# Post-norm attention layer with rotary halves swapped by ScalarE instead of a third projection, and layer-norm outputs made by GpSimd

## The chip, the core and the metric

One core of one Trainium2 chip runs the whole kernel. The metric is the device time of one execution in microseconds (us), taken as the median of several runs.

## The reference

The input x is 8 batches of 512 tokens by 128 channels. A step is an attention layer with 16 heads, a residual and a layer norm, and then a linear layer on block-quantised values, a residual and a second layer norm:

```
q_lat, k_lat, v_lat = x @ Wq_down, x @ Wk_down, x @ Wv_down      # 128 -> 16 heads x 64
q = concat(q_lat @ Wq_up_c, rope(q_lat @ Wq_up_e))               # 4 + 4 columns a head
k = concat(k_lat @ Wk_up_c, rope(k_lat @ Wk_up_e))
v = v_lat @ Wv_up                                                # 8 columns a head
rope(x): x * cos + rot(x) * sin, with rot swapping neighbours: (-x2, x1)
y = softmax(causal(q @ k.T / sqrt(8))) @ v
x = layernorm(x + y @ Wc)
x = layernorm(x + dequant(fp6_blocks_of_32(x)) @ dequant(fp6(weight)).T + bias)
```

## The kernel before, in words

The down and up projections are fused into one 128-column weight each at the start: `w_cer` holds three of them. Kind 0 (projC) gives the plain columns of q and k, kind 1 (projE) the columns that are rotated, kind 2 (projR) the same columns with neighbours exchanged, so that the rotation is projE times cos plus projR times sin, element by element. The result of a product is a 128 x 512 bank: rows 0 to 63 are q, rows 64 to 127 are k, and a row is one column of one head over 512 tokens.

So that bf16 products keep the accuracy of float32, every such bank is split into three bf16 parts (high, middle, rest: `c_parts`, `e_parts`). The parts are written to DRAM as rows (`q_rows`, `k_rows`; L365 to L379) and read back ("placed", L381 to L401) in `q_stack` and `k_stack`, where a head has its 72 rows of products of parts. One write of rows is one transfer for q and three for k.

The work is 32 groups of 4 heads, n = 4b + g: batch step b has groups g = 0 to 3, and a group has 11 slots s. Each engine has its own program, written slot by slot by hand (L158, `all_steps`, steps b from -1 to 8), and the engines are held together by semaphores alone. In group n TensorE makes:

- the query scores of group n + 2 (`query_scores`, L553, six tiles in two banks `sq_ps`), of which VectorE takes the row maxima (`query_max`, L882). A tile may be written when the maximum of the tile two before it is taken.
- the key scores of group n (`key_scores`, L584, ten tiles in two banks `sk_ps`), of which ScalarE makes exponentials (L795) into `probs`, GpSimd clearing the diagonal blocks (affine selects, L1210, L1219, L1223). They wait for a row of maxima: GpSimd splits the maxima of group n + 1 in slot 0 (`max_parts`, L1186 to L1202), TensorE transposes them in slot 3 (the use "mT"), ScalarE copies them in slot 4 (`maxT`, L739), and SyncE sends them to `q_stack` (L425), where the next group's slot 0 needs them.
- the weighted values of group n - 1 (`weigh_values`, L608) in `o_ps`.
- the uses of one more bank, `misc`, which change hands in a fixed order (`misc_uses`, L61). TensorE waits for the release of the use before (`use_before`, L128).

For the batch two steps ahead, projE stands in group 0, slot 7, and VectorE multiplies it by cos in slot 8 (`e_cos`, L943). projC stands in group 1, slot 7. projR stands in group 2, slot 1; ScalarE copies it (`r_sb`, L726), GpSimd multiplies it by sin (`e_sin`, L1258), adds (`e_rot`, L1264), and the split follows: ScalarE `e_parts` high (L772), GpSimd `e_rest` in slot 9 (L1269), and in the next step ScalarE's middle part (L776) and GpSimd's rest (L1237), after which SyncE writes the rows (`write_rotary`, L376) and, when both writes have landed, places the first half of the heads (L392). That half is wanted in group 2 of the step.

For the batch one step behind, group 1 has the output projection ("attn", L540), the first residual and its statistics (VectorE, L950, L816). GpSimd makes the standard deviation, a negated mean and a shift (`scale_and_shift`, L1170), ScalarE makes x1 from them in four pieces in slots 0 to 3 of group 2 (L758), and VectorE quantises it from slot 4 of group 2 to slot 7 of group 3 (amax L959 to t_q L1014). For the batch two steps behind, group 0 has the linear layer ("ffn", L549), the second residual (L928) and statistics, and group 1 the output pieces `out_sb` on ScalarE (L747).

Before the steps, `first_parts` (L831) makes the parts of batches 0 and 1 in the same way in the banks that are still free, and ScalarE's queue writes the rotary rows of batch 0 (L710). After them the last batch runs in halves.

## Time and profile before

| | us |
|---|---|
| median of 3 runs | 414.56 |
| lowest and highest | 412.45, 417.53 |
| the profiled execution | 412.58 |
| its span, first to last instruction | 411.1 |

The granted clock of TensorE was 0.936 of full speed over the span, and 1.00 in the steps from 72.5 us to 387 us. The span holds the start (to about 34 us), the steps 0 to 7 and the last batch's tail. A row of a timeline or a group gives the engine, the line of the kernel, the operation, the tile written and the tile read with their sizes.

### The profile page before, as it was taken

How to read it: one execution, taken by the hardware profiler on the slowest of the kernel's cores; microseconds unless marked ns; L12 is line 12 of the kernel's file. 1: busy time of each engine (PE TensorE's matmuls, PEld its weight loads, DVE VectorE, ACT ScalarE, POOL GpSimd, SP SyncE). 2: the span in 40 equal slices, each digit the busy share in tenths (PEclk: the TensorE clock that was granted, in tenths of full speed). 3: DMA queues.
4: the chain of work that ended last, by engine and by line, in shares of the span. 5: the costliest groups of instructions: out<-in, count | busy, mean ns of one | idle time of the engine just before them, and what ended most of it. 6: DMA issues, size and time to landing. Idle time of an engine off the chain costs nothing.

```text
span 411.1 us, 8103 instructions
## 1 busy us (share of the span) xinstructions
PE 362.3 (88%) x2829; PEld 189.3 (46%) x2869; DVE 315.7 (77%) x541; ACT 250.5 (61%) x497; POOL 209.9 (51%) x394
## 2 busy tenths in 40 slices
PE   8815997999999999999999999999999999987642
PEld 5412443455544554455455544554455444542422
DVE  3665774667799878978897889788978798859485
ACT  1220174766786678667867786677777676768400
POOL 9700133534385648564856467645855435445313
PEclk9865598999999999999999999999999999999956
DMA  8278347513751365336532654267405710001000
GB/s 237 57 174 192 105 93 182 117 53 87 177 126 54 79 169 125 85 78 148 118 85 83 168 118 104 54 158 149 108 28 138 171 31 27 3 4 53 2 26 26
DMA packets 31704, 40.99 MB, mean 100 GB/s; under 512 B 4128, under 2 KB 28064, under 8 KB 29504
## 3 DMA queue, kind: packets, MB, share of 16 engines
q1 hardware_dynamic: 30832, 39.69, 40.2%
q10 hardware_dynamic: 832, 0.79, 0.8%
q8 instruction: 23, 0.38, 0.4%
q14 instruction: 17, 0.14, 0.1%
HBM read 25.40 MB, written 14.68 MB: 97 GB/s over the span
## 4 chain that ended last, share of the span: by engine, by line
PE 50%; DVE 29%; DMA 6%; issue 6%; ACT 5%; POOL 2%; ACTq 1%; SPq 0%; POOLq 0%; DVEq 0%
DVE neg_max L897 13%; PE o_ps L625 12%; PE sq_ps L575 12%; PE sk_ps L600 9%; PE sq_ps L579 4%; PE misc L517 4%; DMA q_stack<-maxT 3%; PE misc L549 2%; ACT x L758 2%; DMA k_rows<-e_parts 2%; ACT probs L795 1%; DVE r_even L1001 1%; PE misc L540 1%; DMA q_stack<-q_rows 1%; DVE amax L959 1%
## 5 line engine op out<-in xcount | busy, mean ns | idle before, releaser
L897 DVE TENSOR_REDUCE neg_max<-sq_ps 128x2 f32<-128x1024 f32 (+2 forms) x192 | 195.2, 1038 | 57.8 <-PE sq_ps L579 56.6
L795 ACT ACTIVATE probs<-sk_ps 128x512 f32<-128x512 f32 x320 | 183.2, 595 | 66.2 <-PE sk_ps L600 62.1
L575 PE MATMUL sq_ps<-k_stack,q_stack 72*128 72x512 bf16 (+3 forms) x512 | 119.1, 313 | 10.5 <-DVE neg_max L897 6.1
L600 PE MATMUL sk_ps<-q_stack,k_stack 128*128 128x128 bf16 (+3 forms) x494 | 109.4, 299 | 9.2 <-ACT probs L795 5.5
L1210 POOL TENSOR_SCALAR_AFFINE_SELECT probs<-probs 128x512 f32<-128x512 f32 x64 | 45.3, 708 | 111.3 <-ACT probs L795 111.3
L625 PE MATMUL o_ps<-probs,v_aug 128*32 128x512 f32 (+3 forms) x1024 | 89.3, 445 | 1.3 <-POOL probs L1210 0.2
L575 PEld LDWEIGHTS sq_ps<-k_stack,q_stack 72*128 72x128 bf16 x512 | 46.9, 100 | 74.0 <-issue 29.4
L579 PE MATMUL sq_ps<-neg_mask,ident_bf 128*128 128x128 bf16 (+2 forms) x330 | 80.2, 243 | 0.0
L600 PEld LDWEIGHTS sk_ps<-q_stack,k_stack 128*128 128x128 bf16 x512 | 42.4, 97 | 49.6 <-ACT probs L795 18.8
L579 PEld LDWEIGHTS sq_ps<-neg_mask,ident_bf 128*128 128x128 bf16 x352 | 35.6, 101 | 5.6 <-issue 0.3
L625 PEld LDWEIGHTS o_ps<-probs,v_aug 128*32 128x32 f32 x1024 | 22.4, 108 | 26.3 <-issue 20.5
L1160 POOL TENSOR_SCALAR max_parts<-neg_max 128x16 bf16<-128x16 f32 x32 | 6.6, 205 | 53.4 <-DVE neg_max L897 53.4
L739 ACT ACTIVATE maxT<-misc 48x128 bf16<-48x128 bf16 x32 | 8.6, 267 | 22.8 <-PE misc L525 22.8
L1219 POOL TENSOR_SCALAR_AFFINE_SELECT probs<-probs 128x512 f32<-128x512 f32 x32 | 20.5, 640 | 0.7 <-ACT probs L795 0.7
L1223 POOL TENSOR_SCALAR_AFFINE_SELECT probs<-probs 128x512 f32<-128x512 f32 x32 | 20.7, 648 | 0.0
L517 PE MATMUL misc<-xT,w_cer 128*128 128x512 f32 x36 | 19.4, 620 | 0.0
L747 ACT ACTIVATE out_sb<-r,shift,rstd 128x128 f32<-128x128 f32 x28 | 13.4, 488 | 8.0 <-POOL shift L1177 8.0
L758 ACT ACTIVATE x<-r,shift,rstd 128x128 f32<-128x128 f32 x28 | 13.6, 486 | 4.5 <-POOL shift L1177 4.5
L1167 POOL TENSOR_TENSOR rstd<-var_eps,neg_half 128x4 f32<-128x4 f32 x14 | 14.2, 1017 | 1.2
L820 DVE BATCH_NORM_STATS2 stats<-r 128x6 f32<-128x128 f32 x56 | 12.2, 281 | 0.5
L789 ACT ACTIVATE o_sb<-o_ps 128x512 f32<-128x512 f32 x16 | 9.6, 597 | 4.9 <-PE o_ps L625 4.2
L525 PEld LDWEIGHTS misc<-ident_bf,max_parts 128*48 128x48 bf16 x32 | 3.2, 99 | 19.6 <-issue 19.6
(158 smaller groups left out, 404.5 us busy)
## 6 DMA issues: line engine op xcount, KB each, us to landing
k_stack<-k_rows SPq DMA_DIRECT2D x15, 576.0 KB
q_stack<-q_rows SPq DMA_DIRECT2D x45, 192.0 KB
k_rows<-c_parts SPq DMA_DIRECT2D x24, 192.0 KB, 3.3
k_rows<-e_parts SPq DMA_DIRECT2D x21, 192.0 KB, 3.2
xT<-in_xT_dram SPq DMA_DIRECT2D x8, 256.0 KB, 2.7
x_res<-in_x_dram SPq DMA_DIRECT2D x8, 256.0 KB, 3.0
out_dram<-out_sb SPq DMA_DIRECT2D x7, 256.0 KB, 3.7
probs<-in_downT_dram SPq DMA_DIRECT2D x3, 512.0 KB, 5.9
```

What stands on the lines that cost most here:

```text
L517: mm = pe.matmul(misc[:], w_cer[:, kind, :], xT[par][:], start=True, stop=True)
L575: pe.matmul(bank[:, i * width:(i + 1) * width], q[0:STACK, h, qb * P:(qb + 1) * P], k[0:STACK, h, 0:width], start=(i == 0), stop=False, sk ...
L579: mm = pe.matmul(diag, ident_bf[:], neg_mask[:, 0:nh, :], start=False, stop=True, skip_group_check=True)
L600: mm = pe.matmul(ps_t[:, col:col + T - kb * P], k[:, h, kb * P:(kb + 1) * P], q[:, h, kb * P:T], start=True, stop=True, skip_group_check=True)
L625: mm = pe.matmul(o_ps[VW * j:VW * (j + 1), q0:q1], v_aug[par][:, kb, HG * g + j, :], p_t, start=(s == 0 and g % 2 == 0), stop=(s == 6 and ...
L758: ins = nc.scalar.activation(x1[:, t, :], r1[:, t, :], ACT.Identity, bias=shift[0][:, t:t + 1], scale=rstd[0][:, t:t + 1])
L795: nc.scalar.activation(probs[g % 2][:, s // 2, half:half + T], sk_ps[s % 2][:], ACT.Exp, scale=SCALE).then_inc(exp_ready, 1)
L897: nc.vector.tensor_reduce(dst, src, AX.X, ALU.max, negate=True).then_inc(sq_taken, 1)
L1167: nc.gpsimd.tensor_tensor(rstd[i][:], var_eps[i][:], neg_half[:], ALU.pow) \
L1210: nc.gpsimd.affine_select(out=d, in_=d, compare_op=ALU.is_ge, fill=0.0, base=0, pattern=[[0, 2], [0, 2], [1, P]], channel_multiplier=-1) \
L1219: nc.gpsimd.affine_select(out=d, in_=d, compare_op=ALU.is_ge, fill=0.0, base=0, pattern=[[0, HG], [1, P]], channel_multiplier=-1) \
L1223: nc.gpsimd.affine_select(out=d, in_=d, compare_op=ALU.is_ge, fill=0.0, base=0, pattern=[[0, HG], [1, P]], channel_multiplier=-1) \
```

## The change

The third product goes. The columns of the rotary weight are stored in another order (all even columns of q and k, then all odd ones), so that the partner of row r is row r + 64 or r - 64. ScalarE copies the bank of projE with its halves swapped into `e_swap`, two copies of 64 rows, and projE takes the place of projR in group 2, slot 1. projR's copy goes. VectorE's product with cos moves from group 0, slot 8, to group 2, slot 3, and waits for both copies. The transposition of the maxima in group 2 moves from slot 3 to slot 5, its copy and transfer with it. `e_rest` moves from group 2, slot 9, to group 3, slot 1.

With that order, the rows of q and of k lie in four pieces of 32 partitions, so the rotary rows are written in eight transfers of half the size instead of four. For batch 0, four of the eight go on ScalarE's queue and four on SyncE's, behind the plain rows. The cos and sin tables are loaded in two transfers.

The negated mean and the shift go. GpSimd makes x1 and `out_sb` with (x - mean) * rstd, four operations of 128 x 128 each: `out_sb` in group 1, slot 3, and x1 in group 2, slot 0. ScalarE's eight pieces go.

The core of the diff (context and renamings are cut):

```diff
@@ misc_uses
-            (0, 7, "projE"), (0, 10, "oT"),
+            (0, 10, "oT"),
             (1, 1, "yT"), (1, 3, "mT"), (1, 5, "attn"), (1, 7, "projC"),
-            (2, 1, "projR"), (2, 3, "mT"),
+            (2, 1, "projE"), (2, 5, "mT"),
@@ sync
+            for two in range(2):
+                sp.dma_start(rotary_sb[64 * two:64 * (two + 1), :, :].rearrange("p k t -> p (k t)"),
+                             rotary.rearrange("(sf two h) k t -> two sf h (k t)", two=2, h=H)[two]) \
+                  .then_inc(w_loaded["rotary"], 16)
...
+            def write_rotary_half(par, two):
+
+                row = DE + 2 * two
+                sp.dma_start(row_view(q_rows[par], row, 2), e_half(par, 0, two)).then_inc(e_written, 16)
+                for j in range(PARTS):
+                    sp.dma_start(row_view(k_rows[par][:, j], row, 2), e_half(par, 1, two)).then_inc(e_written, 16)
@@ tensor
-                for kind, what in ((1, "projE"), (2, "projR"), (0, "projC")):
-                    pe.matmul(first_banks[i][kind], w_cer[:, kind, :], xT[i][:], start=True, stop=True) \
+                for kind, what in ((1, "projE"), (0, "projC")):
+                    pe.matmul(first_banks[i][kind][:], w_ce[:, kind, :], xT[i][:], start=True, stop=True) \
@@ scalar
+            def swap_halves(bank):
+
+                nc.scalar.activation(e_swap[0:64, :], bank[64:128, :], ACT.Copy)
+                nc.scalar.activation(e_swap[64:128, :], bank[0:64, :], ACT.Copy).then_inc(e_swapped, 1)
...
+            nc.scalar.activation(w_ce[:, 1, :].rearrange("p (two sf h) -> p sf two h", two=2, h=H),
+                                 misc[:, C:2 * C].rearrange("p (sf two h) -> p sf two h", two=2, h=H), ACT.Copy) \
...
+                act.wait_ge(bank_ready["projE"], i + 1)
+                reached(act, e_sin_ready, i)
+                swap_halves(first_banks[i][1])
...
                         if (g, s) == (2, 2) and is_later(b + 2):
-                            act.wait_ge(bank_ready["projR"], b + 3)
-                            reached(act, e_sin_ready, b)
-                            nc.scalar.activation(r_sb[:], misc[:], ACT.Copy).then_inc(bank_taken["projR"], 1)
+                            act.wait_ge(bank_ready["projE"], b + 3)
+                            reached(act, e_sin_ready, b + 2)
+                            swap_halves(misc)
...
-                            ins = nc.scalar.activation(out_sb[:, t, :], r2[:, t, :], ACT.Identity,
-                                                       bias=shift[1][:, t:t + 1], scale=rstd[1][:, t:t + 1])
...
-                            ins = nc.scalar.activation(x1[:, t, :], r1[:, t, :], ACT.Identity,
-                                                       bias=shift[0][:, t:t + 1], scale=rstd[0][:, t:t + 1])
@@ vector
-                dve.wait_ge(bank_ready["projE"], i + 1)
+                dve.wait_ge(e_swapped, i + 1)
...
-                        if (g, s) == (0, 8) and is_later(b + 2):
-                            dve.wait_ge(bank_ready["projE"], b + 3)
+                        if (g, s) == (2, 3) and is_later(b + 2):
+                            dve.wait_ge(e_swapped, b + 3)
@@ gpsimd
+            def normalise(i, dst, src, count, ready):
+
+                pool.wait_ge(ln_rstd[i], count)
+                for t in range(TB):
+                    ins = nc.gpsimd.tensor_scalar(dst[:, t, :], src[:, t, :], mean_var[i][:, t, 0:1],
+                                                  rstd[i][:, t:t + 1], ALU.subtract, ALU.mult)
+                ins.then_inc(ready, 1)
...
+                        if (g, s) == (1, 3) and is_batch(b - 2):
+                            pool.wait_ge(out_free, b - 1)
+                            normalise(1, out_sb, r2, b - 1, out_ready)
...
+                        if (g, s) == (2, 0) and is_inner(b - 1):
+                            reached(pool, t_q_ready, b - 1)
+                            normalise(0, x1, r1, b, x1_ready)
...
-                                pool.wait_ge(bank_taken["projR"], cnt)
+                                pool.wait_ge(e_swapped, cnt)
...
-                            if (g, s) == (2, 9):
+                            if (g, s) == (3, 1):
                                 pool.wait_ge(e_hi_ready, cnt)
```

## Rows read from the trace of the kernel before

**Rows 1.** The page of the profile: busy time by engine; the chain by engine.

```profile
PE 362.3 (88%) x2829; PEld 189.3 (46%) x2869; DVE 315.7 (77%) x541; ACT 250.5 (61%) x497; POOL 209.9 (51%) x394
...
PE 50%; DVE 29%; DMA 6%; issue 6%; ACT 5%; POOL 2%; ACTq 1%; SPq 0%; POOLq 0%; DVEq 0%
```

**Rows 2.** Windows of the steps: engines' busy us with counts, clock, DMA share, GB/s.

```profile
260.65:271.74 11.09, 10.95 (x98) 6.27 (x102) 8.50 (x17) 7.11 (x13) 7.12 (x14) 1.00 0.31 76
...
282.47:303.41 20.94, 20.05 (x168) 9.86 (x174) 19.47 (x28) 16.25 (x33) 14.43 (x24) 1.00 0.45 100
303.41:314.30 10.89, 10.35 (x96) 5.84 (x100) 8.31 (x16) 7.00 (x13) 6.93 (x13) 1.00 0.31 75
...
324.68:345.03 20.35, 19.23 (x167) 9.48 (x172) 18.83 (x28) 14.09 (x29) 9.28 (x20) 1.00 0.27 62
```

**Rows 3.** The chain that ended last, in order of time: start, us, what.

```profile
11.16 2.08 PE sk_ps L483 x2
...
14.63 0.70 DVE e_sin L837
...
199.77 0.60 ACT r_sb L726
...
217.06 0.40 PE sq_ps L575 x4
```

**Rows 4.** Timeline of VectorE (DVE), steps 3 and 4: start, us, engine, line.

```profile
200.43 0.96 DVE L897 TENSOR_REDUCE neg_max<-sq_ps 128x2 f32<-128x768 f32 x1 [0.57 <-PE sq_ps L579]
201.65 0.69 DVE L959 TENSOR_REDUCE amax<-x 128x16 f32<-128x512 f32 x1 [0.25 <-ACT x L758]
202.37 0.57 DVE L962 TENSOR_SCALAR mx_scale<-amax 128x16 f32<-128x16 f32 x1
...
211.03 1.03 DVE L1001 SCALAR_TENSOR_TENSOR r_even<-pow,t_q 128x512 f32<-128x512 f32 x1
...
224.23 0.69 DVE L928 TENSOR_TENSOR r<-misc,x1b 128x512 f32<-128x512 f32 x1
...
226.26 1.19 DVE L897 TENSOR_REDUCE neg_max<-sq_ps 128x2 f32<-128x1024 f32 x1
227.37 0.68 DVE L943 TENSOR_TENSOR e_cos<-misc,rotary_sb 128x512 f32<-128x512 f32 x1
```

**Rows 5.** Timeline of TensorE (PE), steps 3 and 4.

```profile
196.57 0.38 PE L600 MATMUL sk_ps<-q_stack,k_stack 128*128 128x512 bf16 x1 [0.16 <-ACT probs L795]
...
225.90 1.08 PE L517 MATMUL misc<-xT,w_cer 128*128 128x512 f32 x2
...
227.70 0.39 PE L575 MATMUL sq_ps<-k_stack,q_stack 72*128 72x128 bf16 x4
```

**Rows 6.** Timeline of GpSimd (POOL), the start and step 3.

```profile
1.37 0.29 POOL L1132 TENSOR_SCALAR_AFFINE_SELECT ident<-ident 128x128 f32<-128x128 f32 x1 [0.24 <-POOL ident_bf L1129]
...
199.51 0.64 POOL L1219 TENSOR_SCALAR_AFFINE_SELECT probs<-probs 128x512 f32<-128x512 f32 x1
...
204.22 1.79 POOL L1264 TENSOR_TENSOR e_rot<-e_cos,e_sin 128x512 f32<-128x512 f32 x1
```

**Rows 7.** Timeline of SyncE's queue (SPq), steps 1, 3 and 4.

```profile
101.36 0.35 SPq L385 DMA_DIRECT2D k_stack<-k_rows  x1
...
186.29 0.34 SPq L385 DMA_DIRECT2D k_stack<-k_rows  x1
...
223.58 0.63 SPq L367 DMA_DIRECT2D q_rows<-e_parts  x1
224.25 2.23 SPq L369 DMA_DIRECT2D k_rows<-e_parts  x3
```

**Rows 8.** The chain in steps 0 and 1: waits for a row of maxima.

```profile
61.63 6.99 DMA q_stack<-maxT
...
105.08 5.91 DMA q_stack<-maxT
```

**Rows 9.** Timeline of VectorE, step 7: amax, and what it waited for.

```profile
370.52 0.69 DVE L959 TENSOR_REDUCE amax<-x 128x16 f32<-128x512 f32 x1 [3.57 <-ACT x L758]
```

More of the change, by code:

```diff
@@ L54 @@
 HALF = H // 2
-ROW_WRITES = 1 + PARTS
+C_WRITES = 1 + PARTS
+E_WRITES = 2 * (1 + PARTS)
 HALF_READS = PARTS + 1
@@ L110, in use_count @@
     n = GROUPS * b + g
-    return {"projC": b + 3, "projE": b + 3, "projR": b + 3, "v": b + 2,
+    return {"projC": b + 3, "projE": b + 3, "v": b + 2,
             "yT": b, "attn": b, "xqT": b - 1 + (g == 3), "ffn": b - 1 + (g == 3), "mT": n + 2, "oT": 2 * b + g // 2}[what]
@@ L120, in use_happens @@
         return is_group(n - 1)
-    if what in ("projC", "projE", "projR"):
+    if what in ("projC", "projE"):
         return is_later(b + 2)
@@ L204, in build @@
         rstd = [sb(f"rstd{i}", [P, TB]) for i in range(2)]
-        neg_mean = [sb(f"neg_mean{i}", [P, TB]) for i in range(2)]
-        shift = [sb(f"shift{i}", [P, TB]) for i in range(2)]
         amax = sb("amax", [P, TB * NQ])
@@ L251, in build @@
         mT_ps = misc[0:PARTS * HG * TB, 0:P // 2].bitcast(BF16)
-        uses = ["projC", "projE", "projR", "v", "yT", "attn", "xqT", "ffn", "mT", "oT"]
+        uses = ["projC", "projE", "v", "yT", "attn", "xqT", "ffn", "mT", "oT"]
         bank_ready = {u: sem(f"{u}_ready") for u in uses}
@@ L302, in build @@
         ln_rstd = [sem(f"ln{i}_rstd") for i in (1, 2)]
-        neg_mean_ready = [sem(f"ln{i}_neg_mean") for i in (1, 2)]
-        shift_ready = [sem(f"ln{i}_shift") for i in (1, 2)]
         x1_ready = sem("x1_ready")
@@ L331, in build, with row_view, e_half @@
         settled = sem("settled")
-        def row_view(rows, row):
-            return rows[:, row:row + DE, :].rearrange("i d (h t) -> (d h) i t", t=T)
-        def q_dst(par, row):
-            return row_view(q_rows[par], row)
-        def k_dst(par, row, i):
-            return row_view(k_rows[par][:, i], row)
+        def row_view(rows, row, count):
+            return rows[:, row:row + count, :].rearrange("i d (h t) -> (d h) i t", t=T)
+        def e_half(par, s, two):
+            p0 = 64 * two + 32 * s
+            return e_parts[par][p0:p0 + 32, :, :]
         block = ctx.enter_context(nc.Block())
@@ L363, in _ @@
             sp.dma_start(bias_sb[:], ffn_b.partition_broadcast(P)).then_inc(w_loaded["late"], 16)
-            def write_rows(par, parts, row, written):
-                sp.dma_start(q_dst(par, row), parts[0:64, :, :]).then_inc(written, 16)
-                for i in range(PARTS):
-                    sp.dma_start(k_dst(par, row, i), parts[64:128, :, :]).then_inc(written, 16)
             def write_plain(b, par):
@@ L378, in write_rotary @@
                 settle(sp, settled)
-                write_rows(par, e_parts[par], DE, e_written)
+                for two in range(2):
+                    write_rotary_half(par, two)
+            def write_rotary_half(par, two):
+                row = DE + 2 * two
+                sp.dma_start(row_view(q_rows[par], row, 2), e_half(par, 0, two)).then_inc(e_written, 16)
+                for j in range(PARTS):
+                    sp.dma_start(row_view(k_rows[par][:, j], row, 2), e_half(par, 1, two)).then_inc(e_written, 16)
             def place_heads(par, h0, h1, placed):
@@ L445, in _ @@
             write_plain(0, 0)
-            sp.wait_ge(c_written, 16 * ROW_WRITES)
-            sp.wait_ge(e_written, 16 * ROW_WRITES)
+            sp.wait_ge(e_parts_ready, 1)
+            write_rotary_half(0, 1)
+            sp.wait_ge(c_written, 16 * C_WRITES)
+            sp.wait_ge(e_written, 16 * E_WRITES)
             place_heads(0, 0, HG, quarter_placed)
@@ L501, in _ @@
             pe.transpose(misc[:, 0:C], xq[:, 0:C], ident[:]).then_inc(ffn_wT_ready, 1)
-            for what in ("projC", "projE", "projR"):
+            for what in ("projC", "projE"):
                 pe.wait_ge(bank_taken[what], 2)
@@ L513, in use_misc @@
                     pe.wait_ge(bank_taken[before[0]], before[1])
-                if what in ("projC", "projE", "projR"):
-                    kind = ("projC", "projE", "projR").index(what)
+                if what in ("projC", "projE"):
+                    kind = ("projC", "projE").index(what)
                     pe.wait_ge(xT_loaded, 16 * (b + 3))
-                    mm = pe.matmul(misc[:], w_cer[:, kind, :], xT[par][:], start=True, stop=True)
+                    mm = pe.matmul(misc[:], w_ce[:, kind, :], xT[par][:], start=True, stop=True)
                 elif what == "v":
@@ L1016, in step @@
                             query_max(n + 2, g, s // 2)
-            dve.wait_ge(w_loaded["rotary"], 16)
+            dve.wait_ge(w_loaded["rotary"], 16 * 2)
             first_parts(0)
```

75 lines of the change are left out of this document (26 added, 49 removed).

## The prediction

> **What bounds the kernel now.** I read the page first [rows 1]: TensorE is busy 88% of a span of 411.1 us, VectorE 77%, and the chain of waits gives TensorE half and VectorE 29%. A share over the whole span does not say where either of them is late, so I went on to the chain in order of time. It repeats every 42.76 us (303.41 less 260.65 in [rows 2]), one batch of four groups, and it changes hands twice in a batch. In groups 0 and 1 it runs down TensorE. In group 2 it goes from the rotary product to ScalarE's copy of it (199.77), through the x1 pieces on ScalarE to VectorE's amax, and then stays on VectorE until TensorE can write the last query tile of group 3 at 217.06 [rows 3]. So two stretches must be priced apart: some 22 us where TensorE ends last, and from about 201 to 217 us where VectorE does.
>
> The kernel holds its own test of what the rotary products are worth. Batch step 5 (from 260.65) makes all three products for a later batch; step 6 (from 303.41) makes none, as no batch is left. Group 0 took 11.09 us with projE and 10.89 us without it, and groups 2 and 3 together 20.94 us with projR, its copy and the e pieces and 20.35 us with none of them [rows 2].
>
> **The change part by part.**
>
> *The product removed, in group 0.* A product takes TensorE 0.91 us in the chain (its two records span 1.08 us [rows 5]). The change leaves slot 7 of group 0 empty and puts projE where projR was (group 2, slot 1), so TensorE's 0.91 us goes from group 0 alone. What is late next? The tile of slot 10 (227.70 [rows 5]) may be written only when the maximum of slot 7 is taken. That maximum stands behind the feed-forward sum and its statistics on VectorE: 224.23, then the maximum from 226.26 for 1.19 us [rows 4], so 227.5. Without the product TensorE is there at 226.8 and waits. The gain is 0.2 us, which is just what 11.09 against 10.89 shows. Six steps by 0.91 us would be 5.5 us; some 1 us is left of it.
>
> *e_cos moved, to group 2.* The 0.6 us that e_cos holds VectorE (227.37 to the next at 227.97 [rows 4]) leave group 0, where VectorE has idle time later, so that is worth nothing. It now stands before the maximum of slot 3 in group 2 and waits for both half copies. ScalarE starts on the product at 199.77 [rows 3]. One copy is 0.60 us, and two in a row run 0.5 apart, each over 512 columns whatever its partitions, so they are done at 200.87. e_cos then runs 200.9 to 201.5, the maximum that began at 200.43 begins at 201.5, and amax at 202.4 instead of 201.65 [rows 4]: **+0.75 us**. Nothing leaves VectorE between there and 217.06, so it goes into the step whole. Bounds: 0.35 (if the copies of 64 rows take half) and 1.0.
>
> *Layer norms on GpSimd.* A 128x128 operation of GpSimd took 0.29 us [rows 6]; the nearest other, 128x512, is 0.64, and I bound the new one by 0.25 and 0.6. Behind max_parts, which ends at 199.56 (the select at 199.51 follows it), four of them give x1 at 200.7, or 202.0 at the dear end, both before the 202.4 at which VectorE now wants it. GpSimd's later work slides by 1.1 us less the 0.4 us it idled: e_rot, 204.22 for 1.79 us [rows 6], ends about 0.6 us later, ScalarE's copy of it and one exponential behind it too, and the next group's first key tile with them. That lies within the 0.75 us by which VectorE is late anyhow. At 0.6 us each it would stick out by some 1 us a step. The four normalisations of out_sb fall between two selects. ScalarE is relieved of eight pieces, but it ends last at nothing in the steady steps except x1, so that relief pays only in the last two steps. There VectorE stood 3.57 us idle for x1 [rows 9]: the two small operations that made the shift go (0.5 us), and pieces in a row instead of between exponentials give a little. I take -0.3 and -0.5 us for steps 6 and 7, bounds -2.5 and +0.5 for both.
>
> *Contention.* r_even took 1.03 us (r_odd, the same shape, 0.68 us) while a select ran, and mx_scale 0.57 us for 16 columns, again beside a select [rows 4]. More GpSimd work, with e_rest now in group 3 beside r_odd and r_even, may add such waits. I take 0, bounds 0 and 0.8 us a step for five steps. The Trainium skill (SBUF — State Buffer, "Who interferes with whom") says that a VectorE instruction with two SBUF inputs and a GpSimd one that reads SBUF exclude each other, whoever is second waiting for the whole of the first. The two rows agree with that; by it the e_rest of 1.3 us beside r_odd would cost up to 0.7 us a step, 421 becoming 424, which is near my upper bound.
>
> *Rotary rows written in eight transfers instead of four.* SyncE issued the four in 0.63 and 2.23 us, and the next ones waited for them to land [rows 7]. No row has a 96-row piece. Nearest rows: 0.34 us (a placing transfer) and 0.65 us (a whole one), so the eight take 2.6 to 5.2 us; half as many rows in each lets me take 0.5 each, 4.0 us. Against 2.87 us that is **1.1 us later**, bounds -0.2 and 2.3. The Trainium skill (SBUF — State Buffer, "Door 1: The DMA port swizzle") has 32 partitions as fast as 64, so the bytes would not move slower; that leaves the issue alone. Behind these writes stands the placing, and behind that the row of maxima without which group 2 can't start. In step 0 TensorE waited for it (61.63 for 6.99 us), in step 1 it came just in time (105.08 for 5.91 us) [rows 8], 9.6 us after the placing was issued at 101.36. In step 3 the placing went out at 186.29 [rows 7] and the key tile at 196.57 [rows 5], 10.3 us on. So there is some 0.5 us of cover (0 to 0.8): steps 0 and 1 lose 1.1 us each, steps 2 to 5 lose 1.1 - 0.5 = 0.6 us, in which the 0.2 us of group 0 is already spent.
>
> *The start.* e_sin ran at 14.63 us, after projR; projE was done at 13.24 [rows 3]. Now two copies end at 14.4, e_cos and e_sin (0.7 each) at 15.8, where e_sin ended at 15.3: +0.4 us; with more transfers behind it I take 0.6, bounds 0 and 1.5.
>
> *mT of group 2* goes from slot 3 to slot 5; its row has until slot 0 of group 3, some 4 us, with a queue that is otherwise empty there, and the write of the c pieces behind it on SyncE is not wanted before the next step. Nothing; 1 us a step if it comes late.
>
> **Sum.** Start 0.6; step 0: 1.1; step 1: 1.1 + 0.75; steps 2 to 5: 4 x (0.75 + 0.6) = 5.4; steps 6 and 7: -0.8. Together +8.2 us on the profiled execution's 412.58 us (411.1 us of span and 1.5 around it): 420.7. That execution lies 2.0 us under the median of the runs, 414.56, so against the median it would be 422.7; I say 421 us, 1.6% over the median.
>
> **The rivals.**
> *A. The transfers are dear* (0.65 us each, so 2.3 us later). For: 0.34 us for placings of far more bytes says that the size of a transfer is not what sets its issue, and the form of these row writes stays. Against: the placings are also whole rows. Steps 0 and 1 lose 2.3, steps 2 to 5 lose 1.8: 0.6 + 2.3 + 3.05 + 10.2 - 0.8 = +15.4, 428 to 430 us.
> *B. The transfers cost nothing* (0.36 us each). Then the 0.2 us of group 0 stays: 0.5 + 0 + 0.75 + 4 x 0.55 - 0.8 = +2.7 us, 416 to 417 us.
> *C. Faster: the idle time in front of amax takes e_cos.* VectorE idles 0.57 us before the maximum at 200.43 and 0.25 before amax [rows 4], and 0.5 before the maximum ahead of them. If ScalarE, rid of the x1 pieces, and TensorE, rid of a product, reach the swap 0.8 us earlier, e_cos lies in that idle time and x1, ready by 200.7, lets amax start at 201.4. Each step then gains 0.25 + 0.2 us, the last two 2.5 together, the transfers costing nothing: -4 to -5 us, 409 us. It decides by whether the swap ends before 200.1. Against: TensorE's order up to that product is unchanged.
> *D. GpSimd's new operations cost 0.6 us or collide.* e_rot, and with it the next group, comes 1 us later a step, five steps on top of the forecast: 426 us.
>
> **How the numbers follow.** Forecast 0.38, A 0.25, B 0.19, C 0.06, D 0.12. The range is 413 to 430 us: B below, most of A and D above. About 2% (8.3 us, so under 406.3 or over 422.9) is what a measurement of this kernel can tell from no change. Faster by over 2% needs a mechanism better than C, whose own estimate is 409: 0.05. Slower by over 2% takes A, most of D and a fifth of the forecast: 0.42. Within: 0.53.
>
> **What would show it.** In a steady step amax begins some 0.75 us later after the start of group 2, with e_cos and the maximum packed in front of it; group 0 is 0.2 us shorter or as long; a wait of the first key tile of group 2 for the row of maxima appears, as large as the eight issues exceed 3.4 us. Four GpSimd pieces are near 0.3 us each. It is wrong if groups 2 and 3 together stay at 20.9 us, or if group 0 loses 0.9 us, or if e_rot and not VectorE leads the next group.

## The result, and the profile after the change

The changed kernel takes 431.75 us (median of 4 runs, 429.95 to 434.5), the kernel before, on the same chip, 414.13 us (4 runs). The ratio is 1.042, 95% interval 1.033 to 1.051: 4.2% slower where the forecast of 421 us had 1.6%, and above the range of 413 to 430. Medians here and below are of all executions of a kernel, while ratios leave out executions in a slower state that any kernel can fall into. The profiled execution took 429.95 us with a span of 427.9 us, 16.8 us more than before.

The page after, busy time and chain by engine, to be held against [rows 1]:

```profile
PE 366.9 (86%) x2853; PEld 188.1 (44%) x2853; DVE 322.1 (75%) x541; ACT 237.7 (56%) x452; POOL 249.1 (58%) x422
...
PE 49%; DVE 25%; DMA 7%; POOL 7%; ACT 5%; issue 4%; SPq 1%; ACTq 1%; POOLq 0%; DVEq 0%
```

GpSimd works 39 us more than before and ScalarE 13 us less. GpSimd's share of the chain has gone from 2% to 7%, VectorE's has fallen from 29% to 25%. That is a first sign against the forecast, in which the lead stayed with VectorE.

Where the time went is read from one steady step of each kernel, cut at the start of each group (step 4: before from 217.82 us, after from 229.42 us). Windows of the kernel before, groups 0 to 3:

```profile
217.82:228.91 11.09, 10.94 (x94) 6.27 (x94) 8.50 (x18) 7.18 (x14) 7.13 (x14) 1.00 0.32 79
228.91:239.64 10.73, 10.52 (x89) 5.88 (x91) 8.67 (x20) 8.13 (x18) 4.55 (x12) 1.00 0.70 168
239.64:250.37 10.73, 10.29 (x82) 4.88 (x82) 9.29 (x13) 9.20 (x20) 9.14 (x15) 1.00 0.54 114
250.37:260.58 10.21, 9.77 (x84) 4.98 (x84) 10.18 (x16) 7.06 (x15) 5.29 (x10) 1.00 0.37 92
```

Windows of the changed kernel, the same four groups:

```profile
229.42:240.30 10.88, 10.49 (x93) 5.83 (x92) 8.30 (x17) 7.25 (x14) 7.23 (x13) 1.00 0.35 85
240.30:251.03 10.73, 10.73 (x91) 5.88 (x90) 8.27 (x19) 6.86 (x14) 7.49 (x15) 1.00 0.71 160
251.03:264.52 13.49, 10.43 (x84) 4.89 (x83) 11.56 (x15) 8.50 (x17) 11.11 (x16) 1.00 0.58 116
264.52:274.43 9.91, 9.83 (x86) 4.98 (x85) 9.65 (x15) 6.76 (x15) 6.02 (x10) 1.00 0.23 63
```

The first number of a row is its length. Group 0 is 0.2 us shorter, group 1 the same, group 2 is 2.76 us longer and group 3 is 0.3 us shorter: +2.25 us a step, all of it in group 2, at a full granted clock. In group 2 TensorE is busy for 10.43 of 13.49 us: it waits. GpSimd is busy for 11.11.

What GpSimd does there: its timeline in the changed kernel, group 2 of step 4.

```profile
253.71 3.15 POOL L1167 TENSOR_SCALAR x<-r,mean_var,rstd 128x128 f32<-128x128 f32 x4
256.81 0.65 POOL L1210 TENSOR_SCALAR_AFFINE_SELECT probs<-probs 128x512 f32<-128x512 f32 x1
...
259.75 1.70 POOL L1255 TENSOR_TENSOR e_sin<-e_swap,rotary_sb 128x512 f32<-128x512 f32 x1
261.53 1.39 POOL L1261 TENSOR_TENSOR e_rot<-e_cos,e_sin 128x512 f32<-128x512 f32 x1
```

and its groups of instructions by line, over the whole run (busy us and mean ns of one; the idle time before them):

```profile
L1167 POOL TENSOR_SCALAR x<-r,mean_var,rstd 128x128 f32<-128x128 f32 x28 | 22.0, 798 | 0.0
L1167 POOL TENSOR_SCALAR out_sb<-r,mean_var,rstd 128x128 f32<-128x128 f32 x28 | 22.0, 797 | 0.2 <-POOL rstd L1160 0.2
```

A piece takes 0.80 us, not the 0.29 us of the select that the forecast went by [rows 6], and not the 0.6 us of its dear end. Four are 3.15 us, and from then on GpSimd has no gap until e_rot ends at 262.9, 11.9 us after the start of the group. In the kernel before it ended 9.1 us after it. ScalarE's queue stands still for it, and TensorE behind that. Timelines of ScalarE and TensorE in the changed kernel:

```profile
262.95 0.63 ACT L767 ACTIVATE e_parts<-e_rot 128x512 bf16<-128x512 f32 x1 [2.48 <-POOL e_rot L1261]
263.49 1.74 ACT L790 ACTIVATE probs<-sk_ps 128x512 f32<-128x512 f32 x3
```

```profile
264.21 0.38 PE L606 MATMUL sk_ps<-q_stack,k_stack 128*128 128x512 bf16 x1 [1.64 <-ACT probs L790]
```

An exponential behind the copy of e_rot on ScalarE holds a bank that the first key tile of the next group needs. That is the sign that the prediction named for being wrong: e_rot, not VectorE, leads group 3.

VectorE is late too, by what the forecast had it late, and a little more. Its timeline in the changed kernel:

```profile
255.15 0.69 DVE L936 TENSOR_TENSOR e_cos<-misc,rotary_sb 128x512 f32<-128x512 f32 x1 [1.13 <-ACT e_swap L704]
...
256.89 0.69 DVE L952 TENSOR_REDUCE amax<-x 128x16 f32<-128x512 f32 x1 [0.19 <-POOL x L1167]
```

amax begins 5.86 us after the start of the group, where it was 4.77 before (244.41, in the group from 239.64): 1.09 us later, against the 0.75 us of the forecast.

The rest of the 16.8 us lies at the start and in the early steps: the start and step 0 lose 1.6 us, step 1 loses 4.66 us, step 2 loses 3.06, steps 3 to 5 the 2.25 each, and all behind them 0.7. (Steps 1, 2 and 3 start at 90.53, 132.30 and 175.06 us before, and at 92.16, 138.59 and 184.41 us after.)

### The profile page after: what moved, and what is told of

It is laid out like the page before. It is cut to its first block, busy times and chain, and to the rows that moved or that the text cites. A ratio compares the mean times of both kernels' runs of the same rounds, so it can differ in the third digit from the quotient of the medians.

```text
span 427.9 us, 8108 instructions
## 1 busy us (share of the span) xinstructions
PE 366.9 (86%) x2853; PEld 188.1 (44%) x2853; DVE 322.1 (75%) x541; ACT 237.7 (56%) x452; POOL 249.1 (58%) x422
## 4 chain that ended last, share of the span: by engine, by line
PE 49%; DVE 25%; DMA 7%; POOL 7%; ACT 5%; issue 4%; SPq 1%; ACTq 1%; POOLq 0%; DVEq 0%
PE o_ps L631 12%; PE sq_ps L581 12%; PE sk_ps L606 11%; DVE neg_max L890 9%; DMA q_stack<-maxT 5%; PE sq_ps L585 4%; DMA rotary_sb<-in_rotary_dram 3%; POOL x L1167 2%; PE misc L523 2%; ACT probs L790 2%; DVE stats L815 2%; PE misc L555 2%; PE misc L526 1%; DVE mx_scale L955 1%; POOL e_sin L1255 1%
## 5 line engine op out<-in xcount | busy, mean ns | idle before, releaser
L606 PE MATMUL sk_ps<-q_stack,k_stack 128*128 128x512 bf16 (+3 forms) x512 | 116.0, 304 | 15.3 <-ACT probs L790 9.4
L585 PE MATMUL sq_ps<-neg_mask,ident_bf 128*128 128x128 bf16 (+2 forms) x352 | 89.3, 254 | 0.0
L1167 POOL TENSOR_SCALAR out_sb<-r,mean_var,rstd 128x128 f32<-128x128 f32 x28 | 22.0, 797 | 0.2 <-POOL rstd L1160 0.2
L1167 POOL TENSOR_SCALAR x<-r,mean_var,rstd 128x128 f32<-128x128 f32 x28 | 22.0, 798 | 0.0
L523 PE MATMUL misc<-xT,w_ce 128*128 128x512 f32 x24 | 13.9, 661 | 0.0
L1153 POOL TENSOR_SCALAR max_parts<-max_rest 128x16 bf16<-128x16 f32 x32 | 8.4, 262 | 6.3 <-POOL max_rest L1186 6.3
```

What stands on the lines that cost most here:

```text
L523: mm = pe.matmul(misc[:], w_ce[:, kind, :], xT[par][:], start=True, stop=True)
L585: mm = pe.matmul(diag, ident_bf[:], neg_mask[:, 0:nh, :], start=False, stop=True, skip_group_check=True)
L606: mm = pe.matmul(ps_t[:, col:col + T - kb * P], k[:, h, kb * P:(kb + 1) * P], q[:, h, kb * P:T], start=True, stop=True, skip_group_check=True)
L1167: ins = nc.gpsimd.tensor_scalar(dst[:, t, :], src[:, t, :], mean_var[i][:, t, 0:1], rstd[i][:, t:t + 1], ALU.subtract, ALU.mult)
```

## The experiments

The kernel before ran beside each kernel on the same chip (medians 414.0 to 415.5 us), and ratios are against it. The theories: **G**, GpSimd's dear pieces; **V**, e_cos and the two copies in the stretch where VectorE ends last; **T**, the eight transfers.

### Both norms back on ScalarE

The changed kernel with the pieces, the negated mean and the shift as before. The edit, and the same for x1:

```diff
-                            normalise(1, out_sb, r2, b - 1, out_ready)
+                            ins = nc.scalar.activation(out_sb[:, t, :], r2[:, t, :], ACT.Identity,
+                                                       bias=shift[1][:, t:t + 1], scale=rstd[1][:, t:t + 1])
```

> The changed kernel, with the outputs of both layer norms made by ScalarE again; the swap stays. Theory G (GpSimd's pieces take 0.80 us each, so its queue in group 2 is what ends last): groups 2 and 3 fall from 23.4 us to about 21.7 us (20.94 before, and 0.75 for the product with cos), 418 to 421 us in all. Theory V (the product with cos behind both half copies is most of it): groups 2 and 3 stay above 22.5 us, 425 us or more. Theory T (eight transfers): the waits for the row of maxima stay, and the time too, above 427 us.

Measured: 421.78 us, ratio 1.020 (1.014 to 1.026). That is nearest to Theory G, 0.8 us above its 418 to 421. So some 10 us of the 17.6 come from the norms, and the swap with its eight transfers costs 8. Half of these 8 us lie in step 1, which took 45.89 us where before took 41.77. Two windows of this kernel, groups 2 and 3 of step 4:

```profile
246.49:257.95 11.46, 10.35 (x83) 4.82 (x83) 9.71 (x14) 9.89 (x21) 8.38 (x14) 1.00 0.41 92
257.95:268.69 10.74, 9.85 (x85) 4.90 (x84) 10.71 (x16) 7.12 (x15) 6.60 (x10) 1.00 0.40 106
```

22.20 us, where before took 20.94. VectorE leads again, and two terms make the 1.26. Its timeline:

```profile
250.60 0.69 DVE L961 TENSOR_TENSOR e_cos<-misc,rotary_sb 128x512 f32<-128x512 f32 x1 [1.13 <-ACT e_swap L708]
...
252.08 0.68 DVE L977 TENSOR_REDUCE amax<-x 128x16 f32<-128x512 f32 x1
...
263.89 1.12 DVE L1027 SCALAR_TENSOR_TENSOR r_even<-pow,r_even 128x512 f32<-128x512 f32 x1
```

amax comes 5.59 us after the group's start, 0.82 later than before (forecast 0.75). The second r_even takes 1.12 us where it took 0.68: GpSimd's e_rest, which the change moved into group 3 (261.83 for 1.58 us), has pushed a select into its time. That is 0.44 us of contention, read from the timelines; no run moved e_rest alone in this kernel.

### Only x1 back on ScalarE

```diff
-                            normalise(0, x1, r1, b, x1_ready)
+                            ins = nc.scalar.activation(x1[:, t, :], r1[:, t, :], ACT.Identity,
+                                                       bias=shift[0][:, t:t + 1], scale=rstd[0][:, t:t + 1])
```

> As the first, but only x1 goes back to ScalarE; out_sb stays on GpSimd (group 1). Theory G, sharpened: group 1 of the changed kernel is no longer than before (10.73 us), so the four pieces of out_sb cost nothing and the time equals that of the first run within 1 us. Rival: GpSimd's load as a whole counts, then it lies half way between the first run and the changed kernel.

Measured: 421.74 us, ratio 1.021 (1.013 to 1.029), the same as with both back. The four pieces of out_sb on GpSimd cost as much there (3.2 us of its time) and nothing in the kernel: in group 1 of the changed kernel GpSimd is busy for 7.49 us of 10.73. The whole loss of the norms is x1's, in group 2.

### The norms alone, and with e_rest late

The kernel before with both norms on GpSimd, its three products kept.

> The kernel before with nothing but both layer norms' outputs on GpSimd. Theory G: x1 some 1 us later and e_rot some 2.4 us later in a step, about 2 us a step in five steps, 423 to 427 us. Theory V or T: 414 to 417 us, as the kernel before.

Measured: 433.06 us, ratio 1.043 (1.035 to 1.052). That misses the 423 to 427: this half of the change costs as much as the whole. The next run moved e_rest to group 3, to see whether its wait on GpSimd was the reason:

```diff
-                            if (g, s) == (2, 9):
+                            if (g, s) == (3, 1):
                                 pool.wait_ge(e_hi_ready, cnt)
```

> The kernel before with both norms on GpSimd, as in the run with the norms alone (433.1), but with e_rest in group 3, slot 1, where the change puts it, instead of group 2, slot 9. Theory Q (e_rest, waiting on GpSimd for ScalarE's copy of the late e_rot, holds up the selects behind it; that stall is why the norms alone cost as much as the whole change): 426 to 429 us, and the stretch at half clock at the end of group 2 goes. Rival K (the first key tile of group 3 waits for e_rot through ScalarE alone, and the place of e_rest is nothing): 432 to 434 us, the half clock stays.

Measured: 432.48 us, ratio 1.044 (1.035 to 1.053): the place of e_rest is nothing. Its windows show why the parts do not add up. Groups 2 and 3 of step 3, then of step 4:

```profile
204.41:218.10 13.69, 10.46 (x83) 4.89 (x82) 11.17 (x15) 7.97 (x16) 11.10 (x16) 0.98 0.53 118
218.10:229.35 11.25, 11.17 (x85) 5.20 (x84) 8.96 (x14) 6.71 (x14) 5.16 (x10) 0.87 0.14 39
...
251.18:264.66 13.48, 10.24 (x83) 4.88 (x83) 10.95 (x14) 7.93 (x16) 11.11 (x16) 1.00 0.53 114
264.66:274.58 9.92, 9.83 (x86) 4.99 (x85) 9.66 (x15) 6.77 (x15) 6.03 (x10) 1.00 0.21 64
```

In step 4 the two groups take 13.48 and 9.92 us, 23.40 together, which is what the whole change takes in them (13.49 and 9.91). When e_rot ends last, the swap's 0.82 us on VectorE lies hidden beside it; the swap adds nothing there, and saves its 0.2 us in group 0. In step 3 the granted clock behind the wait is 0.87 in the mean and the same group takes 11.25 us: 1.33 us more. Step 5 has such a stretch too, the profiled execution of the whole change has none in steps 2 to 5. One execution of this kernel took 426.6 us at a mean granted clock of 0.946, the other three 432.3 to 432.8 us at 0.911 to 0.919. How often each kernel meets such a stretch was not measured, so medians this close do not rank the norms alone against the whole change.

### The eight transfers alone

The kernel before with its rotary rows written in eight transfers, as the change writes them.

```diff
-                write_rows(par, e_parts[par], DE, e_written)
+                for two in range(2):
+                    write_rotary_half(par, two)
```

> The kernel before with nothing but the rotary rows written in eight transfers instead of four. Theory T: the row of maxima is late in steps 0, 1 and 2 and by a little in the later ones, 419 us or more. Theories G and V: 0.7 us later in steps 0 and 1 and next to nothing after, 414 to 416 us.

Measured: 413.34 us, ratio 0.998 (0.994 to 1.002, 10 runs). Theory T is out for the transfers alone. In step 0 of the changed kernel the eight were issued in 3.56 us (0.36, 1.38, 0.43 and 1.39), 0.44 each in the mean; the four took 2.87 us in the rows of the forecast and 2.57 us in most other steps.

### What makes a GpSimd piece 0.80 us

```diff
-                    ins = nc.gpsimd.tensor_scalar(dst[:, t, :], src[:, t, :], mean_var[i][:, t, 0:1],
-                                                  rstd[i][:, t:t + 1], ALU.subtract, ALU.mult)
+                    ins = nc.gpsimd.tensor_scalar(dst[:, t, :], src[:, t, :], 0.0,
+                                                  1.0, ALU.subtract, ALU.mult)
```

> The changed kernel, but GpSimd's eight pieces take the constants 0 and 1 in place of the mean and the deviation of each partition, so they copy r1 and r2: the normalisation of both layer norms is left out of the values. Theory P (the 0.80 us of a piece is the price of the operands read from each partition): pieces of 0.30 us or little more, GpSimd's queue in group 2 gets 2 us shorter, the e_rot of a steady step ends near 10 us after the start of group 2 instead of 11.8, and the kernel takes 420 to 424 us, as the versions with x1 on ScalarE (421.7). Theory R (0.80 us is what a tensor_scalar over 128x128 f32 costs on GpSimd whatever its scalars): pieces of 0.75 to 0.85 us and 430 to 433 us.

Its groups of instructions by line:

```profile
L1167 POOL TENSOR_SCALAR x<-r 128x128 f32<-128x128 f32 x28 | 17.4, 645 | 0.0
```

Measured: 426.06 us, ratio 1.033 (1.027 to 1.039). Neither figure that was named: a piece takes 0.645 us with constants, so 0.15 us of the 0.80 is the operands read from each partition, and 0.65 us is the operation itself over 128 columns, more than twice a select of that size. The four take 2.48 us instead of 3.15, and e_rot ends 10.95 us after the start of group 2 (step 4) instead of 11.9. The step hardly follows: it takes 44.93 us instead of 45.01. Group 2 is 0.94 us shorter and group 3 0.84 us longer, for now VectorE ends last. Its timeline in this run:

```profile
255.79 0.68 DVE L952 TENSOR_REDUCE amax<-x 128x16 f32<-128x512 f32 x1
256.50 1.19 DVE L955 TENSOR_SCALAR mx_scale<-amax 128x16 f32<-128x16 f32 x1
...
258.97 1.06 DVE L961 TENSOR_TENSOR t_q<-x,mx_inv 128x512 f32<-128x512 f32 x1
```

amax begins 5.59 us after the start of the group, as with the norms on ScalarE. But mx_scale takes 1.19 us beside GpSimd's c_parts (256.50 to 257.66), and t_q 1.06 us beside its e_sin (from 258.22 for 1.26), where with the norms on ScalarE they took 0.48 and 0.68. That is 1.09 us of VectorE's time, and 43.83 + 1.09 = 44.92 us is the step. So x1 on GpSimd costs in a further way: it pushes GpSimd's later operations beside VectorE's. The median is 5.7 us lower, the profiled executions differ by only 1.3 us (428.65 against 429.95), and where the rest went these traces do not show.

### The swap out of group 2

The changed kernel with its norms on ScalarE, and the product, copies and e_cos in group 0:

```diff
-            (0, 10, "oT"),
+            (0, 7, "projE"), (0, 10, "oT"),
...
-            (2, 1, "projE"), (2, 5, "mT"),
+            (2, 3, "mT"),
...
-                        if (g, s) == (2, 2) and is_later(b + 2):
+                        if (g, s) == (0, 8) and is_later(b + 2):
```

> The changed kernel with both norms on ScalarE (421.8), and the product, both half copies and e_cos moved back from group 2 to group 0, slots 7 and 8; mT of group 2 back in slot 3, e_rest back in slot 9. Nothing of the rotation but e_sin, e_rot and e_rest is then left in group 2. Theory V (the swap costs only by its place: e_cos behind two copies in the stretch where VectorE ends last): amax is back at 4.8 us or less after the start of group 2, a steady step takes 42.5 to 42.8 us, the kernel 411 to 415 us, the +1 us of the start left. Rival S (ScalarE's 1.1 us of copies instead of one 0.6 us copy delays exponentials wherever they stand): a step of 43.3 to 43.8 us, 418 to 421 us.

Measured: 412.49 us, ratio 0.997 (0.994 to 1.000, 10 runs). Theory V holds for the time, not for the step, which takes 43.0 us, 0.3 us more than before. Windows of step 5, groups 0, 1, and 2 with 3:

```profile
260.53:272.50 11.97, 11.28 (x95) 6.27 (x95) 8.60 (x18) 8.66 (x17) 7.50 (x15) 1.00 0.33 77
272.50:283.23 10.73, 10.73 (x91) 5.88 (x91) 8.67 (x20) 7.84 (x18) 4.20 (x10) 1.00 0.75 179
283.23:303.57 20.34, 19.37 (x166) 9.45 (x165) 19.59 (x28) 15.65 (x33) 14.23 (x24) 1.00 0.36 89
```

Groups 2 and 3 fall to the 20.35 us of a step that makes no product [rows 2], 0.6 us less than before. Group 0 gives 0.88 us back, since TensorE's next product waits for two copies and e_cos in a row. Letting a copy and e_cos overlap was not tried. What the kernel gets back elsewhere lies in step 0, whose group 2 took 9.35 us at full granted clock where before took 11.43 us at 0.87, and in the last batch's tail (25.8 us against 26.9).

### The rotation earlier, without and with GpSimd's norms

From the kernel of the last section, e_sin and e_rot moved to group 1 as well:

```diff
-                            if (g, s) == (2, 4):
+                            if (g, s) == (1, 5):
                                 pool.wait_ge(e_swapped, cnt)
```

> As the run before it, and e_sin and e_rot on GpSimd moved from group 2, slots 4 and 6, to group 1, slots 5 and 6, the copy of e_rot from slot 8 to slot 2 of group 2, e_rest from slot 9 to slot 4. Theory Q (what leads the next group is GpSimd's late e_rot and the copy behind it): with it out of group 2 a step gets 0.2 to 0.8 us shorter than in the run before it, 407 to 413 us. Rival N (VectorE's row of quantisation ends last anyway, and 3 us more of GpSimd in group 1 slow c_rest and the first residual): within 0.3 us a step of it either way, 411 to 416 us.

Measured: 414.3 us, ratio 1.002 (0.999 to 1.006): nothing is gained, for with ScalarE's x1 e_rot does not lead; rival N. The same placing with both norms on GpSimd:

> The changed kernel, both norms on GpSimd, but the product, copies and e_cos in group 0, slots 7 and 8, e_sin and e_rot in group 1, slots 5 and 6, the copy of e_rot in group 2, slot 2: GpSimd's queue behind x1 then holds no e_rot for which the next key tiles wait. Theory G (GpSimd's 3.15 us of x1 hurt because e_rot stands behind them): step from 45.0 to 43.2 to 44.0 us, of which up to 1 us by amax waiting for x1, which is ready 5.8 us after the start of group 2; the kernel 415 to 421 us. Rival X (x1 itself is what comes too late, through amax and all of VectorE behind it, or through the selects behind x1): a step of 44.5 us or more, 425 to 432 us.

Measured: 425.2 us, ratio 1.027 (1.020 to 1.034). Rival X, with the step at 45.02 us: taking e_rot away from behind x1 does not cure it. (That the step is as long as that of the whole change is chance: group 0 takes 11.97 us here, as in the run with the swap in group 0, and 10.88 in the change. In the profiled executions this kernel is 4.8 us ahead of the change at the start of step 2, and 4.3 us at the end.) Its timeline of VectorE shows the second way in which x1 is late:

```profile
207.34 0.69 DVE L952 TENSOR_REDUCE amax<-x 128x16 f32<-128x512 f32 x1 [2.00 <-POOL x L1167]
```

amax waits 2.00 us for x1 and begins 5.85 us after the start of its group (201.49). Groups 2 and 3 took 22.33 us here and 20.55 in the run just before: 1.78 us a step. Of these, 1.37 us are x1 reaching VectorE late, for in the run before amax began 4.48 us after the start of the group. The other 0.41 us are VectorE's next operations beside GpSimd's (t_q 0.96 us against 0.68, the first pow 0.83 against 0.62, mx_scale 0.47 against 0.56). With e_rot behind it too, as in the change, they took 23.40: 1.07 us more.

### The tables, and the early steps

```diff
-            for two in range(2):
-                sp.dma_start(rotary_sb[64 * two:64 * (two + 1), :, :].rearrange("p k t -> p (k t)"),
...
+            sp.dma_start(rotary_sb[:], rotary).then_inc(w_loaded["rotary"], 16)
```

> The changed kernel with the cos and sin tables in one transfer, their rows ordered beforehand. If the later start (first row maximum 36.46 us against 35.46) comes of e_cos waiting for the second table transfer, the first row maximum is at 35.4 to 35.8 us and the kernel gains 0 to 1 us: 430.5 to 431.8 us. If it comes of the two copies ahead of e_cos, 36.3 us or more stays and the time is unchanged.

Measured: the first row maximum at 35.40 us, and 430.9 us, ratio 1.037 (1.029 to 1.044). The start's 1.0 us came of the second table transfer, not of the copies. What it is worth in the total, 0.9 us by the medians, lies within the spread of the four executions of each.

Then one copy for TensorE's sake, and the halves swapped by transfers:

```diff
-                            swap_halves(misc)
+                            nc.scalar.activation(e_bank[:], misc[:], ACT.Copy).then_inc(bank_taken["projE"], 1)
...
+                        sp.dma_start(e_swap[0:64, :], e_bank[64:128, :]).then_inc(e_moved, 16)
+                        sp.dma_start(e_swap[64:128, :], e_bank[0:64, :]).then_inc(e_moved, 16)
```

> From the run with the swap in group 0 (412.5): ScalarE makes one copy of the whole bank, which frees it for TensorE, two transfers of SyncE swap the halves from that copy, and e_cos reads the copy in group 1, slot 4, where VectorE idled 1.19 us; the cos and sin tables come in one transfer, ordered beforehand. Theory V (in group 0 the two copies and e_cos in a row hold up the next product, 11.97 us against 11.09; groups 2 and 3 without a product or a copy take 20.33 us against 20.94): group 0 back to 10.9 to 11.3 us, groups 2 and 3 stay at 20.3, a step of 42.2 to 42.5 us, the kernel 407 to 411 us. Rival (e_cos with two inputs in SBUF or the transfers beside the placing cost it elsewhere in group 1): a step of 42.8 to 43.1 us, 411 to 414 us.

Measured: 424.7 us, ratio 1.024 (1.018 to 1.030), a miss. Groups 0 and 1 were as hoped (11.06 and 10.73), but the transfers stood behind the placing of the second half. Its timeline of GpSimd:

```profile
211.98 1.27 POOL L1281 TENSOR_TENSOR e_sin<-e_swap,rotary_sb 128x512 f32<-128x512 f32 x1 [2.36 <-DMA e_swap<-e_bank]
```

Issued at 202.57 and 203.16, they landed at 211.9. Group 3 of steps 1 to 3 then ran at a granted clock of 0.81, 0.87 and 0.79 (it took 12.13 us in step 3; in step 4, at full clock, 9.90). Issued ahead of that placing instead:

> From the run with the halves swapped by two transfers (424.7), in which group 0 took 11.06 us and group 1 10.73 us as hoped, but the transfers, queued behind the placing of the second half of the heads, landed some 8 us after their issue, so that e_sin waited 2.36 us and led group 3. Here SyncE issues them at the start of group 1, ahead of the row of maxima and that placing. Theory V (the product, its copy and e_cos cost next to nothing in groups 0 and 1 once nothing waits for them): e_sin waits for no transfer, groups 2 and 3 take 20.3 us, a step 42.1 to 42.3 us, the kernel 408 to 411 us. Rival D (transfers of 256 partitions' rows on this queue collide with the row of maxima or the placing wherever they stand): a step of 42.8 us or more, 412 us or more.

Measured: 415.41 us, ratio 1.001 (0.997 to 1.005, 12 runs). The step is right (window of step 5) and the time is not; step 1 (the first row) takes 43.37 us where before took 41.77:

```profile
92.59:135.96 43.37, 39.55 (x333) 20.30 (x337) 34.80 (x54) 29.92 (x59) 23.35 (x42) 1.00 0.48 113
...
262.32:304.44 42.12, 40.67 (x345) 21.61 (x349) 36.84 (x63) 31.31 (x64) 25.91 (x48) 1.00 0.50 116
```

Steps 0 and 1 are the ones that wait for a row of maxima [rows 8], and here they waited 7.27 and 8.40 us for it, where the run with the swap in group 0 waited 5.72 and 6.43. So these two steps went back to ScalarE's copies:

```diff
+                            if b < 2:
+                                swap_halves(misc)
+                            else:
```

> As the run with the earlier transfers (415.4, no faster than before though its steady step is 42.12 us against 42.76), but batch steps 0 and 1 swap with ScalarE's two copies, as the run with the swap in group 0 does, and only steps 2 to 5 with the transfers. Theory W (what steps 0 and 1 lose is the wait for a row of maxima that everything issued ahead of it on SyncE makes longer, and the half clock behind that wait; the start and step 1 of the whole change lose their 4.7 us more than a steady step in the same way): step 2 starts near 131.5 us as in the run with the swap in group 0, the steady step is 42.1 us, the kernel 408.5 to 411 us. Rival (steps 0 and 1 vary from kernel to kernel for reasons of the start, not of the queue): step 2 starts at 133 us or later, 411 to 415 us.

Measured: **409.01 us, ratio 0.986** (0.981 to 0.991, 6 runs), faster than both kernels. Its windows of step 5 (groups 0, 1, and 2 with 3):

```profile
257.19:268.25 11.06, 11.06 (x95) 6.31 (x94) 8.25 (x17) 7.56 (x15) 7.11 (x14) 1.00 0.32 76
268.25:278.99 10.74, 10.74 (x92) 5.89 (x91) 9.02 (x20) 8.14 (x18) 4.59 (x13) 1.00 0.73 173
278.99:299.32 20.33, 19.36 (x166) 9.44 (x165) 19.58 (x28) 15.65 (x33) 14.22 (x24) 1.00 0.47 107
```

Step 2 starts at 130.58 us (before: 132.30, the earlier transfers in all steps: 135.96), and a step takes 42.13 us instead of 42.76. The start of step 2, the step and the time are those of Theory W, but only half of its reason is borne out. Step 0 gained: its wait for the row is 5.76 us instead of 7.27, its group 2 takes 9.36 us at full clock instead of 11.65 at 0.77, and step 1 starts at 87.26 us instead of 92.59. Step 1 gained nothing, 43.32 us against 43.37, with a wait of 7.45 us. This kernel also has the cos and sin tables in one transfer, as the two before it.

## Why the prediction was wrong, point by point

**The price of a GpSimd piece.** This is the step that failed. It was taken from an affine select of 128x128, 0.29 us, and bounded by 0.6 us, the next row at hand being 128x512 and so thought to be dearer than anything of 128 columns. It measured 0.80 us. An operation's price was read from the size of its tile, while the kind of the operation decided. The trace of before had a warning: GpSimd's e_rot over 128x512 took 1.79 us where a select of 128x512 took 0.64 [rows 6]. (That e_rot ran beside VectorE's t_q; e_sin, of the same kind and size, took 1.27 us, still twice a select.) Of the gap between the forecast of +8.2 us and the 16.8 us of the span, some 4.4 us lie in steps 2 to 5, 2.8 in step 1 and 1.5 behind step 5.

**What hides the norms.** "A little later, hidden under 0.75": the logic was right and came out the other way round. With 3.15 us of x1 instead of 1.2, e_rot ended 2.7 us later, and it is VectorE's 0.82 that lies hidden under it. Of the 2.25 us a step the runs assign 1.07 to the swap (the first experiment's step of 43.83 us) and the other 1.18 to x1 on GpSimd; they are not independent, for x1 alone costs as much as both (the two runs with the norms alone). Rival D had this mechanism, with 0.6 us and a price of 1 us a step, at 0.12: a right mechanism, a size too small.

**e_cos behind the copies: +0.75.** 0.82 measured with the norms on ScalarE, and its place and reason as forecast. Its cost in groups 2 and 3 was 1.26 all the same, because of the next term.

**Contention: 0, bounds 0 and 0.8 a step.** With the norms on ScalarE 0.44 us, at the second r_even beside a select that e_rest pushed there. With x1 on GpSimd there is more: another 1.09 us at mx_scale and t_q in step 4 of the run with constants, which alone is above the bound. The Trainium skill (SBUF — State Buffer, "Who interferes with whom") says that an operation of VectorE with both inputs in SBUF and a GpSimd one that reads SBUF shut each other out; this trace agrees, with r_even at 1.12 us against 0.68. Of the two rows that the prediction called in agreement, r_even is such a case; mx_scale has one input in SBUF and is none. The 0.7 us named in the prediction beside that rule was nearer than the 0 that I took, though it was laid to e_rest itself.

**The product in group 0: -0.2.** 11.09 became 10.88: right. Windows of a step that lacks the work were good evidence; the 20.35 us of groups 2 and 3 came back to 0.02 us in the last kernels too.

**Eight transfers: +1.1 in steps 0 and 1, +0.6 after.** Wrong. They are issued in 0.7 us more than the four of the forecast's rows, and alone they cost nothing (0.998). In step 0 the row of maxima is waited for as long as before (7.01 us from its issue, 6.99 in [rows 8]). Rival B had this term right. In step 1 of the changed kernel the eight took 4.98 us to issue (97.47 to 102.45), and what they add there to the wait for the row is not separated.

**Start and step 0: 0.6 + 1.1; measured 1.6 together.** Right in sum by luck. 1.0 us of the start was the second table transfer (not in the sum at all). Another 0.6 us lies in group 2 of step 0 (12.03 us against 11.43), where the swap stands and where the sum had only the transfers; there ScalarE's two copies, and an exponential behind them, stand in the chain. **Step 1: +1.85; measured 4.66.** It waited 6.92 us for the row of maxima that took 5.91 us before [rows 8]. Behind amax the chain then holds mx_scale at 2.46 us (last section), 2.0 us more than in step 4, and a stretch at the lower clock follows. The changed kernel's windows:

```profile
122.00:126.00 4.00, 0.95 (x8) 0.55 (x9) 3.97 (x6) 1.91 (x4) 2.07 (x3) 1.00 0.79 190
126.00:130.00 4.00, 4.00 (x21) 1.63 (x20) 3.40 (x8) 0.60 (x1) 1.32 (x5) 0.58 0.03 7
```

TensorE worked 0.95 of 4 us while VectorE was busy for 3.97, and then ran at a granted clock of 0.58 in the mean, mostly at the lower of its two levels (1.2 GHz). How the 4.66 us divide between wait, VectorE and clock was not measured by a run of its own. But the norms are not what it hangs on: with both back on ScalarE step 1 still took 45.89 us, 4.12 more than before, with a wait of 7.66 us and a granted clock of 0.87 in group 2. With the swap in group 0 as well, the eight transfers kept, it took 42.30. So in these executions most of it comes with the swap standing in group 2.

**Steps 6 and 7: -0.3 and -0.5.** Step 6 lost 0.8 us, step 7 lost 1.05, and the tail behind them gained 1.2. In the last steps amax had waited 3.57 us for x1 from ScalarE [rows 9]; from GpSimd it waits 4.61 in step 7. That relief hung on the same cheap piece.

## What to carry to other kernels

Price a moved operation by a row of the same kind on the same engine. Where the trace has none, the price is open, and a short run of that operation alone settles it: here even the dearest large row of GpSimd (e_rot, 1.79 us for 512 columns), scaled to 128 columns, gives an estimate of 0.45 us against the 0.80 measured. Moving work to an engine with a low busy share is free only where nothing waits behind it: the same four pieces cost nothing in group 1 and 1.2 to 2.5 us a step in group 2. And where two edits load the same stretch, the longer one hides the shorter: undo each alone before crediting either. A longer queue on one engine also moves its later operations beside those of another, and the collisions are part of the price.

## What the runs showed of the hardware that was not expected

GpSimd's subtract-and-multiply of 128x128 f32 takes 0.80 us with its two scalars read from each partition and 0.645 us with constants, against 0.29 us for a select of that tile; VectorE makes the same piece in 0.35 us in the tail and ScalarE in 0.49 us.

A very small operation of VectorE can take as long as several GpSimd operations beside it. In step 1 of the changed kernel:

```profile
119.79 2.46 DVE L955 TENSOR_SCALAR mx_scale<-amax 128x16 f32<-128x16 f32 x1
```

while GpSimd ran c_parts (from 119.23), a select and e_sin (to 122.21) without a gap. In step 4 the same operation takes 0.47 us. The Trainium skill (SBUF — State Buffer, "Who interferes with whom") lists VectorE's tensor_scalar among the forms that can take the ports it shares with GpSimd, and has the second comer wait for the whole of the other's instruction. Here its 2.46 us span the ends of three of them, 2.0 us more than in step 4 and all of it in the chain of step 1. In the run with constants it took 1.19 us beside c_parts alone. No run prices this for the kernel as a whole.

Two transfers of 64 partitions within SBUF, 256 KB together, landed 9 us after their issue when they stood behind the placing of eight heads on the same queue; issued ahead of it, no e_sin waited for them in the steady steps.
